# A decoder layer on one core: layer norms moved between engines, maxima in one row, idle PSUM banks used at both ends, and a new order

**Profile.** One profiled execution on the slowest core, in us unless ns is written; L12 is line 12 of the kernel. 1 busy time (PEld: TensorE's weight loads), 2 busy tenths in 40 slices (PEclk: granted clock), 3 DMA queues, 4 the chain that ended last, 5 costly groups with the idle time before them and its releaser, 6 DMA issues.

```text
span 222.3 us, 5680 instructions
## 1 busy us (share of the span) xinstructions
PE 191.4 (86%) x1922; PEld 130.1 (59%) x1922; DVE 171.7 (77%) x474; ACT 111.1 (50%) x241; POOL 108.1 (49%) x200
## 2 busy tenths in 40 slices
PE   7877597989999899999989998998989797877665
PEld 7764364556566568646854685666557366446054
DVE  5847979987998999998889997997898973544320
ACT  2215243576876475678525963583672683331120
POOL 7644524664839435727355356456344646323130
PEclk9999969999999999999999999999999999799557
DMA  4861310311112112011003001210120001000000
GB/s 110 268 191 47 89 47 24 85 51 52 52 38 65 52 36 72 16 54 52 23 16 87 18 25 50 74 52 13 43 59 3 25 3 50 3 1 24 0 0 24
DMA packets 19892, 11.07 MB, mean 50 GB/s; under 512 B 2692, under 2 KB 19588, under 8 KB 19864
## 3 DMA queue, kind: packets, MB, share of 16 engines
q1 hardware_dynamic: 19864, 10.72, 17.2%
HBM read 3.16 MB, written 1.05 MB: 19 GB/s over the span
## 4 chain that ended last, share of the span: by engine, by line
PE 33%; issue 27%; DVE 22%; POOL 12%; ACT 4%; DVEq 0%; POOLq 0%; ACTq 0%
PE ffn_bank L896 7%; PE self_bank L896 7%; DVE xn L696 5%; PE pv_bank L896 4%; DVE negmax L768 4%; PE max_pair L896 4%; POOL probs L477 3%; PE soft_pair L896 3%; POOL rstd L451 3%; PE cross_bank L896 3%; POOL base L509 2%; DVE stats L671 2%; ACT probs L587 1%; PE self_bank L900 1%; POOL vareps L446 1%
## 5 line engine op out<-in xcount | busy, mean ns | idle before, releaser
L768 DVE TENSOR_REDUCE negmax<-max_pair 128x4 f32<-128x1024 f32 (+1 forms) x48 | 58.1, 1211 | 2.9 <-PE max_pair L896 2.8
L587 ACT ACTIVATE probs<-soft_pair 128x1024 f32<-128x1024 f32 x48 | 49.2, 1025 | 8.4 <-PE soft_pair L896 7.9
L477 POOL TENSOR_SCALAR_AFFINE_SELECT probs<-probs 128x512 f32<-128x512 f32 (+1 forms) x48 | 38.0, 795 | 29.3 <-ACT probs L587 29.2
L896 PE MATMUL ffn_bank<-W,x3T 128*128 128x8 f32 (+1 forms) x64 | 24.5, 480 | 2.9 <-DVE hraw L852 1.4
L896 PE MATMUL pv_bank<-probs,vs 128*32 128x128 f32 (+1 forms) x512 | 25.3, 340 | 0.3 <-DVE x L799 0.3
L494 POOL TENSOR_TENSOR hid<-hraw,cw 128x256 f32<-128x256 f32 x16 | 10.0, 623 | 27.3 <-DVE hraw L852 13.2
L896 PEld LDWEIGHTS pv_bank<-probs,vs 128*32 128x32 f32 x512 | 14.9, 113 | 11.6 <-issue 3.4
L696 DVE TENSOR_SCALAR xn<-x,mv,rstd 128x128 f32<-128x128 f32 x32 | 15.3, 524 | 5.9 <-POOL rstd L451 5.9
L896 PE MATMUL soft_pair<-qs,ks 64*128 64x256 bf16 (+1 forms) x256 | 18.8, 246 | 0.1
L896 PE MATMUL max_pair<-ks,qs 64*128 64x128 bf16 (+1 forms) x256 | 18.7, 245 | 0.0
L896 PE MATMUL ffn_bank<-taps,x3T 128*128 128x128 f32 x128 | 18.2, 289 | 0.0
(11 more groups left out here) (120 smaller groups left out, 390.3 us busy)
## 6 DMA issues: line engine op xcount, KB each, us to landing
ks<-kparts SPq DMA_DIRECT2D x48, 64.0 KB, 2.0
qs<-qparts SPq DMA_DIRECT2D x48, 64.0 KB, 2.0
out_dram<-result SPq DMA_DIRECT2D x8, 128.0 KB, 1.8
ctxin<-ctxT_dram SPq DMA_DIRECT2D x1, 896.0 KB, 8.8
xin<-x_dram SPq DMA_DIRECT2D x1, 768.0 KB, 10.8
W<-weights_dram SPq DMA_DIRECT2D x1, 710.0 KB, 6.2
qs<-maxparts SPq DMA_DIRECT2D x32, 4.0 KB
xin<-x_dram SPq DMA_DIRECT2D x2, 128.0 KB, 3.6
```

The costliest lines, as they stand in the source:

```text
L477: nc.gpsimd.affine_select(out=v, in_=v, compare_op=ALU.is_ge, fill=0.0, base=0, pattern=[[0, n], [1, P]], channel_multiplier=-1).then_inc( ...
L587: nc.scalar.activation(probs[b.par][g][:, k, :], soft_pair[:, :], ACT.Exp).then_inc(exp_done, 1)
L768: nc.vector.tensor_reduce(maxima, max_pair[:, :].rearrange("p (u h k) -> p u h k", u=2, h=n), AX.X, ALU.max, negate=True).then_inc(max_rea ...
L896: return nc.tensor.matmul(out, lhsT, rhs, start=start, stop=stop, skip_group_check=True)
```

**Timings so far.**

| | value |
|---|---|
| time, median of 3 runs (range) | 223.18 us (221.54 to 223.29) |
| profiled execution, span | 222.3 us |
| PE busy | 191.4 us (86%) |
| DVE busy | 171.7 us (77%) |
| ACT busy | 111.1 us (50%) |
| POOL busy | 108.1 us (49%) |
| DVE reducing the scores (48 instructions) | 58.1 us, mean 1211 ns |
| POOL adding a bias to a 128x256 tile (8 instructions) | 5.8 us, mean 727 ns |
| mean granted clock of TensorE, share of full | 0.954 |

**Computes.**

```python
x = x + attn(layernorm(x), Wqkv, Wproj, bproj)        # phi(q) @ (phi(k)^T v) / normalizer
x = x + xattn(layernorm(x), ctx, Wq, Wk, Wv, Wo)      # softmax over 256 keys, causal
x = x + ffn(layernorm(x), Wr, router_bias, Wg, Wu, Wd, conv_w, conv_b)
# ffn: top 2 of 8 experts by sigmoid(x Wr) + bias; 4 are silu(x Wg) * (x Wu) @ Wd,
#      2 return x, 1 returns relu(x), 1 returns nothing; plus a causal depthwise conv of 4 taps + conv_b
```

**Patch.**

- Self attention and cross attention: POOL multiplies x by rstd alone (`scale_x`, `scale_x1`), and the mean is taken out by weights that PE multiplies once with a centring matrix (`centre_weights`), ACT copying them. The rstd of x is computed for batches 0, 1, 2-3 and 4-7 together. For the expert block DVE computes -mean * rstd for each token and ACT applies it (`normalise_x2`).
- The maxima of batches 1 to 6 go into one row of 32 partitions and are sent once; those of batches 0 and 7 still go in two halves. The row is made in `pv_bank` (batch 0) or `cross_bank` instead of `max_pair`, and sits in rows 62 and 63 of each half of the partitions.
- Self attention of batch 1 works in `ffn_bank`, that of batch 2 in half of `soft_pair`, the expert block of batch 6 in `self_bank`, and that of batch 7 in both banks of `max_pair`.
- The first tap of the convolution, with its bias, is applied by ACT (`first_tap`), and PE adds it through an identity matrix; POOL's addition of that bias goes.
- The first loads go out on two queues, SP's and ACT's, and the weights come in three pieces. ACT also issues some of batch 0's stacking transfers.
- The order of the steps is new on every engine. The expert block of a batch comes later in PE's order.

```diff
-        load.0.0 load.0.5 load.0.7 load.0.3 load.0.1 load.0.6 load.0.9 load.0.8 load.0.4 load.0.2 hi_k.0.0 mid_k.0.0
+        load.0.0 load.0.5 load.0.6 load.0.7 load.0.9 load.0.4 load.0.2 mid_k.0.0 lo_k.0.0 hi_k.0.0 hi_q.0.1
...
+        load.0.3 load.0.8 load.0.1 hi_k.0.0 centred.0.0 xnT.0.0 act_q.0.0 xnT.1.0 act_q.1.0 act_kv.0.0 mid_k.0.0
...
-        self_x_t.0.0 self_q1.0.0 self_kv.0.0 self_sum.0.0 self_out.0.0 self_o_t.0.0 self_proj.0.0 self_x_t.1.0
+        cross_k.0.0 centre_weights.0.0 centre_weights.0.1 self_x_t.0.0 self_q1.0.0 self_x_t.1.0 cross_v.0.0
+        self_q1.1.0 self_kv.0.0 self_kv.1.0 self_sum.0.0 self_out.0.0 self_sum.1.0 self_o_t.0.0 self_out.1.0
...
-        pv.7.1 ffn_gate_up.6.1 out_t.7.0 o2_t.7.0 ffn_hid_t.6.0 o_proj.7.0 ffn_down.6.0 ffn_x_t.7.0 ffn_router.7.0
-        ffn_gate_up.7.0 ffn_gate_up.7.1 ffn_hid_t.7.0 ffn_down.7.0
+        pv.7.0 pv.7.1 ffn_x_t.6.0 ffn_gate_up.5.1 ffn_router.6.0 out_t.7.0 ffn_gate_up.6.0 o2_t.7.0 o_proj.7.0
+        ffn_hid_t.5.0 ffn_gate_up.6.1 ffn_down.5.0 ffn_x_t.7.0 ffn_router.7.0 ffn_hid_t.6.0 ffn_gate_up.7.0
+        ffn_gate_up.7.1 ffn_down.6.0 ffn_hid_t.7.0 ffn_down.7.0
...
+SCORE_ROWS = MAX_ROW = 62
...
+NEAR, FAR = 3 * C, 7 * C
+RSTD1 = ((0, 1), (1, 2), (2, 4), (4, 8))
+SPLIT = (0, B - 1)
+ROWS_BEFORE = (0, 2, 3, 4, 5, 6, 7, 8, 10)
...
+        def self_bank_of(b):
+            return {1: ffn_bank[:, :], 2: soft_pair[:, 512:1024]}.get(b.c, self_bank[:, :])
+        def ffn_banks(b):
+            return {B - 2: (self_bank[:, :], self_bank[:, :]), B - 1: (max_pair[:, 0:512], max_pair[:, 512:1024])}.get(
+                b.c, (ffn_bank[:, :], ffn_bank[:, :]))
+        def row_bank(b):
+            return pv_bank if b.c == 0 else cross_bank
+        def row_index(b, g):
+            return ROWS_BEFORE[b.c] + (g if b.c in SPLIT else 0)
...
+            def scale_x(b, _):
+                wait_x(pool, b)
+                pool.wait_ge(rstd_done[1], 1 + sum(first <= b.c for first, _ in RSTD1[1:]))
+                if b.since(2):
+                    pool.wait_ge(pe_x_t, b.count(1, -1))
+                nc.gpsimd.tensor_tensor(xs[1][b.par][:, :, :], xin[:, b.c, :, :],
+                                        rstd1[:, b.c, :].unsqueeze(2).to_broadcast([P, T, C]), ALU.mult).then_inc(xs_done[1], 1)
+            def scale_x1(b, _):
+                pool.wait_ge(x1_done, b.count(1, 1))
+                pool.wait_ge(rstd_done[2], b.count(1, 1))
+                if b.since(2):
+                    pool.wait_ge(pe_norm_t, b.count(1, -1))
+                nc.gpsimd.tensor_tensor(xs[2][b.par][:, :, :], x1[b.c % 4][:, :, :],
+                                        rstd[2][b.par][:, :].unsqueeze(2).to_broadcast([P, T, C]), ALU.mult).then_inc(xs_done[2], 1)
...
+            def normalise_x2(b, _):
+                act.wait_ge(nmr_done, b.count(1, 1))
+                if b.since(2):
+                    act.wait_ge(pe_ffn_x_t, b.count(1, -1))
+                    act.wait_ge(skip_done, b.count(2, -2))
+                for t in range(T):
+                    nc.scalar.activation(xn3[b.par][:, t, :], x2[b.par][:, t, :], ACT.Identity, bias=nmr3[b.par][:, t:t + 1],
+                                         scale=rstd[3][b.par][:, t:t + 1]).then_inc(xn3_done, 1)
...
+            def first_tap(b, _):
+                act.wait_ge(x3T_done, b.count(1, 1))
+                act.wait_ge(far_in, 16)
+                if b.since(2):
+                    act.wait_ge(pe_down, b.count(1, -1))
+                nc.scalar.activation(tap0[b.par][:, :], x3T[b.par][:, 0:S], ACT.Identity, bias=w["conv_b"],
+                                     scale=w["conv"][:, 0:1]).then_inc(tap0_done, 1)
...
-            def normalise(n):
-                t = norm[n]
-                def go(b, _):
-                    dve.wait_ge(rstd_done[n], b.count(1, 1))
-                    if b.since(2):
-                        dve.wait_ge({1: pe_x_t, 2: pe_norm_t, 3: pe_ffn_x_t}[n], b.count(1, -1))
-                        if n == 3:
-                            dve.wait_ge(relu7_done, b.count(2, -2))
-                            dve.wait_ge(skip_done, b.count(2, -2))
-                    for i in range(T):
-                        nc.vector.tensor_scalar(t["out"][b.par][:, i, :], source(n, b)[:, i, :], t["mv"][b.par][:, i, 0:1],
-                                                t["rstd"][b.par][:, i:i + 1], ALU.subtract, ALU.mult).then_inc(xn_done[n], 1)
-                return go
+            def shift_of_x2(b, _):
+                dve.wait_ge(rstd_done[3], b.count(1, 1))
+                if b.since(2):
+                    dve.wait_ge(xn3_done, b.count(2, -2))
+                nc.vector.scalar_tensor_tensor(out=nmr3[b.par][:, :], in0=mv[3][b.par][:, :, 0], scalar=-1.0, in1=rstd[3][b.par][:, :],
+                                               op0=ALU.mult, op1=ALU.mult).then_inc(nmr_done, 1)
...
             def max_mid(b, g):
-                dve.wait_ge(maxhi_done, b.count(2, g + 1))
-                if b.since(1):
-                    dve.wait_ge(max_in[g], b.count(32))
-                nc.vector.tensor_tensor(maxparts[g][:, 1, :], max_pair[0:16, 0:P],
-                                        maxparts[g][:, 0, :], ALU.subtract).then_inc(max_read, 1)
+                i = row_index(b, g)
+                dve.wait_ge(maxhi_done, i + 1)
+                if i >= 2:
+                    dve.wait_ge(max_in[i % 2], rows_sent(i - 2))
+                n = 16 if b.c in SPLIT else 32
+                nc.vector.tensor_tensor(maxparts[i % 2][0:n, 1, :], row_bank(b)[0:n, 0:P],
+                                        maxparts[i % 2][0:n, 0, :], ALU.subtract).then_inc(maxmid_done, 1)
...
+            def centre_weights(_, what):
+                pe.wait_ge(centre_ready, 2)
+                pe.wait_ge((qkv_in, near_in)[what], 16)
+                at, n, name = ((0, 3 * C, "qkv"), (3 * C, C, "q"))[what]
+                mm(pv_bank[:, at:at + n], centre[:, :], w[name]).then_inc(pe_centre, 1)
             def self_x_t(b, _):
-                pe.wait_ge(xn_done[1], b.count(2, 2))
-                if b.since(1):
-                    pe.wait_ge(x1_done, b.count(1))
-                two_transposes(self_bank, norm[1]["out"][b.par]).then_inc(pe_x_t, 1)
+                pe.wait_ge(xs_done[1], b.count(1, 1))
+                if b.since(3):
+                    pe.wait_ge(x1_done, 1 if b.c == 3 else b.count(1))
+                two_transposes(self_bank_of(b), xs[1][b.par]).then_inc(pe_x_t, 1)
             def self_q1(b, _):
                 pe.wait_ge(xnT_done, b.count(1, 1))
-                pe.wait_ge(qkv_in, 16)
-                mm(self_bank[:, 0:S], w["qkv"][:, 0:C], xnT[b.par][:, :]).then_inc(pe_q1, 1)
+                pe.wait_ge(centred_done, 1)
+                mm(self_bank_of(b)[:, 0:S], centred[:, 0:C], xnT[b.par][:, :]).then_inc(pe_q1, 1)
             def self_kv(b, _):
                 pe.wait_ge(q_act, b.count(2, 2))
                 for i in range(T):
-                    ins = mm(self_bank[:, i * 2 * C:(i + 1) * 2 * C], xnT[b.par][:, i * P:(i + 1) * P], w["qkv"][:, C:3 * C])
+                    ins = mm(self_bank_of(b)[:, i * 2 * C:(i + 1) * 2 * C], xnT[b.par][:, i * P:(i + 1) * P], centred[:, C:3 * C])
                 ins.then_inc(pe_kv, 1)
...
-                n = PER_BATCH * b.c + u + g
+                n = UNITS * b.c + u
...
             def maxrow(b, g):
-                pe.wait_ge(max_read, b.count(PER_BATCH, 4 * g + 3))
-                nc.tensor.transpose(max_pair[0:16, 0:P], negmax[:, g, :, :, :].rearrange("p u h t -> p (u h t)"),
-                                    ident[:, :]).then_inc(pe_maxrow, 1)
+                i = row_index(b, g)
+                split = b.c in SPLIT
+                pe.wait_ge(max_read, b.count(UNITS, 3 * g + 3 if split else UNITS))
+                if i == 0:
+                    pe.wait_ge(centred_done, 1)
+                if b.since(1):
+                    pe.wait_ge(rest_done["q"], min(b.c + 2, B))
+                if i:
+                    pe.wait_ge(maxmid_done, i)
+                first, n = (16 * g, 16) if split else (0, 32)
+                nc.tensor.transpose(row_bank(b)[0:n, 0:P], negmax[b.par][:, first:first + n], ident[:, :]).then_inc(pe_maxrow, 1)
...
             def ffn_x_t(b, _):
-                pe.wait_ge(xn_done[3], b.count(2, 2))
-                if b.since(1):
+                pe.wait_ge(xn3_done, b.count(2, 2))
+                if b.c == 0:
+                    pe.wait_ge(x1_done, 2)
+                elif b.c < B - 2:
                     pe.wait_ge(result_done, b.count(1))
-                two_transposes(ffn_bank, norm[3]["out"][b.par]).then_inc(pe_ffn_x_t, 1)
+                elif b.c == B - 2:
+                    pe.wait_ge(x1_done, B)
+                else:
+                    pe.wait_ge(max_read, UNITS * B)
+                two_transposes(ffn_banks(b)[0], xn3[b.par]).then_inc(pe_ffn_x_t, 1)
...
             def ffn_down(b, _):
```

(104 more changed lines are left out.)

431 lines of the change are left out of this document (211 added, 220 removed).

**Forecast.** It took TensorE to bound the middle, VectorE close behind, and chains of waits both ends. Gains of 4 (middle) + 3 (front) + 4 + 1.5 (tail) = 12.5 us took 223.2 to 210.7 us, range 203 to 218.

**Outcome.** Faster: a run takes 8.9% less time than it did.

The changed kernel takes 204.93 us (median of 4 runs, 202.01 to 207.19), the kernel before 223.24 us (median of 4, 221.54 to 223.98): 0.911 of the time, with a 95% interval of 0.901 to 0.921. The prediction was 210.7 us, with a range of 203 to 218.

A forecast was written before the change was run, and what follows sets the result against it.

The forecast's parts named there:

- TensorE's own work hardly changes: Whole kernel: TensorE's work stays nearly the same, with a centring product added and the tap returning as an identity product.
- the 22 us of norms: Norms taken off VectorE, 15.3 + 6.7 = 22.0 us, replaced by GpSimd multiplications and ScalarE passes; not gained as time.
- The middle, 4 us forecast: Between 60 and 180 us: half of TensorE's idle 8.1 us is gained, 4 us.
- The front, 3 us forecast: Front: two self attentions side by side in two banks fill holes of 9.4 us; 3 us gained after paying for centring.
- The tail, 4 us of idle time and 1.5 of clock forecast: Tail: separate banks for batches 6 and 7 gain 4 of 11.9 us idle TensorE, a fuller TensorE 1.5 us.
- The clock's term: Tail: 1.5 us from a fuller TensorE, whose last product of 24 instructions took 5.10 us at the low clock.
- The slower side, 231 us: GpSimd's scaling delays TensorE 1 us in each of eight batches, late expert blocks lengthen the tail; slower chance 0.06.

The follow-up runs named there:

- the two small parts undone: The changed kernel with all loads and stacking transfers on SyncE's queue and the convolution's first tap back on TensorE, its bias left out: 206.73 us.

**Why the prediction was right, with the clock's share too small.**

It forecast a faster kernel, 12.5 us less, and 18.3 were measured; the time of 204.9 us lies in the range of 203 to 218 us, near its lower end. **The main cause: the idle PSUM banks at both ends and the relief of VectorE together allow an order in which TensorE, the engine that bounds the kernel, has fewer holes: 21.5 us of idle time instead of 30.9.** With the last expert blocks back in one bank, and so one after the other, the changed kernel took 18.3 us more; with the norms ahead of both attentions back on VectorE, 12.7 more; with the first self attentions back in one bank, 13.6 more. Put alone into the kernel before, in its old order, the banks of the last blocks gave 2.4 us and the norms on GpSimd 3.0. The two kernels without the banks needed an order placed anew by hand, so their figures are upper bounds. Of the smaller parts, one row of maxima made in the maxima's own banks took 5.1 us more, and two rows there 33.0, while one queue for the loads and the tap back on TensorE made about 1 us (in a kernel that leaves out the convolution's bias).

The profiled spans differ by 22.3 us (222.3 and 200.0). On TensorE that is 9.4 us less idle (30.9 and 21.5) and 12.9 us less busy (191.4 and 178.5). Of the 12.9, an estimate by busy time times the missing share of the clock gives 7.0 to the clock: 32.89 x 0.04 = 1.3 in front and 22.11 x 0.26 = 5.7 in the tail. Six transposed rows fewer, of 0.28 us, make 1.7, and the centring adds 1.0. The remaining 5.2 us were not settled, so the forecast that TensorE's own work hardly changes was off by that much.

The clock comes second. One run of the kernel before had a clock of 0.991 and took 219.55 us, still 17.5 us more than the changed kernel at 1.0 (202.06 us, on the same chip). And the 1.3 us in front aren't the change's: two kernels with this front untouched, and only their tail changed, ran it at a clock of 1.00, and reached the first exponential at 40.9 and 41.4 us, not at 42.5.

- **Which engine bounds the middle.** The prediction said TensorE, with VectorE close behind, and that the 22 us of norms would therefore not come back as time. That held for the whole change: VectorE's busy time fell by 21.8 us in all, while the idle time of TensorE between the first and the last exponential fell from 11.1 to 8.4 us. In the new order VectorE's load isn't free, though: 8.45 us of instructions that nothing waits for cost 4 us at full clock, and up to 13.6 in executions with a lower one. TensorE's waits for the norms there, 4.7 us before, are gone, but its largest wait is now one for ScalarE's exponentials (the first two lines are of the kernel before, the third of the changed one):

```profile
PE ffn_bank L900 <- DVE xn L696: 2.5, 3, 1.1
PE cross_bank L900 <- DVE xn L696: 2.2, 4, 1.0
PE soft_pair L980 <- ACT probs L659: 3.6, 6, 1.1
```

- **The middle, 4 us forecast.** By idle time 2.6 us. The middle is 18.3 us shorter, but most of that is work that moved: it holds 102 products fewer, and the two ends hold 35 and 66 more.
- **The front, 3 us forecast.** 1.9 us of idle time, not as an earlier first exponential (it came 1.3 us later) but as 35 products more behind it. The window's length would have hidden this gain; the counts show it.
- **The tail, 4 us of idle time and 1.5 of clock forecast.** The idle time was 4.9 us. The clock's term was too small: by the estimate above it is 5.7 us. The prediction had the row that showed it, a last product of 5.10 us, and took 1.5 us for it; at full clock the same product takes 2.96 us, and the two products of 512 columns in the last block 1.0 us each, not 2. Useless products in the tail of the kernel before took 3.3 us off it, in its old banks and order, so this much at least is the clock's alone. The banks and the clock can't be parted further: the new banks alone raised the tail's clock from 0.74 to 0.88.
- **The slower side, 231 us, with GpSimd as the new bottleneck.** It didn't come about: its multiplications took 614 ns each, less than the 727 of its additions of the same size, and GpSimd was busy for 64.7 of the middle 120 us.

The prediction added its terms as if each part paid by itself, and that its sum came near is in part luck: the idle time gained, 9.4 us, is below the 11 it had forecast, and the rest of the gain in the profiled spans came from the clock and from the busy time that stays open. The losses of single undone parts, 12.7, 18.3 and 13.6 us, sum to more than double the gain, and the gains of single parts to a fraction of it. The new order alone isn't measured: it starts the block of batch 6 before that of batch 5 has left its bank, so it needs the banks.

**What to carry to other kernels.**

Where an engine is as busy in the middle as TensorE was here (93%), look for the gain at the ends: what work can be moved there, and which bank or buffer stops it from moving. Cut windows at events of the program and compare the counts in them, not only their lengths. Price a low granted clock as busy time times the missing share, as an upper estimate (here 5.7 us in the tail, of which useless products gave back 3.3), and compare the executions of both kernels that had nearly the full clock. If one stretch with holes has it, try some useless products in a free bank there first: that test is cheap, and it also shows how much of a gain by a new order may be the clock's.

**What the runs showed of the hardware.**

The clock can fall behind a short hole far from the ends. In the run with the tail's banks undone, TensorE waited 1.74 us for a transfer ahead of 88.54 us, and its clock was at half rate, 0.50 or 1.2 GHz of 2.4, in the 5 us from 90 to 95 (the last line, in the columns of the windows above):

```profile
88.54 0.39 PE L977 MATMUL max_pair<-causal,picks 64*128 64x256 bf16 x4 [1.74 <-DMA qs<-qparts]
89.09 0.69 PE L981 MATMUL self_bank<-ident,xs 128*128 128x128 f32 x2
90.25 0.69 PE L981 MATMUL ffn_bank<-ident,xn 128*128 128x128 f32 x2
90.00:95.00 5.00, 5.00 (x44) 2.47 (x44) 2.16 (x4) 2.98 (x6) 1.31 (x3) 0.50 0.01 3
```

In the run with the two small parts undone the same wait took 1.93 us, ahead of 92.42 us, and the clock was 0.55 from 95 to 100. The changed kernel has the hole too, of 1.32 us ahead of 87.89 us, and in the profiled execution its clock stayed at 1.00. Executions of one program differ: the changed kernel spanned 200.0 us at 1.0 and 205.2 at 0.975, and with six products in that hole and nine in others five of six executions were at 0.991 or above. Where the clock fell in the changed kernel's other executions isn't known, as they weren't profiled.

The Trainium skill, in "TensorE: Matmul & The Clock Gate", section "What's actually happening", says that the throttled state is the default and that activity releases it, with two levels, 1.2 and 2.4 GHz. The traces agree. At the end of the kernel before, the two products of 512 columns took 1.96 and 2.08 us where the clock was near one half, and 1.02 us each where useless products in the holes kept it full. From 200 us to the end the clock was 0.69 with TensorE's holes as they are, and 1.00 once useless products, 38 in the tail, filled them.
